# Summing the expert outputs inside each mixture's program, with ScalarE and GpSimd taking the second output

**Trace summary.** The page is one execution under the profiler, slowest core; times in us unless marked ns, Lnnn a source line. Parts: engine busy times, 40 slices in busy tenths (PEclk is TensorE's granted clock), DMA queues, the critical chain, the costliest instruction groups (busy, mean ns, idle before and its releaser), DMA issues. The chain is left out here.

```text
span 1795.0 us, 24967 instructions
## 1 busy us (share of the span) xinstructions
PE 1290.3 (72%) x7424; PEld 1131.0 (63%) x7424; DVE 1147.1 (64%) x3071; ACT 878.3 (49%) x1455; POOL 814.9 (45%) x810
## 2 busy tenths in 40 slices
PE   2599995446656630279989769989955249999957
PEld 2499995334545520268878659888944238888847
DVE  6878885665646636753322497778776567777844
ACT  1388892115646620232222477666621117777736
POOL 1888881777777770000000010122004777777751
PEclk9899996558989975699999899999965559999988
DMA  5499500444646625211010499700003646887728
GB/s 192 109 273 268 132 1 28 136 128 156 193 147 191 192 86 157 67 35 35 24 48 23 119 273 270 167 1 1 1 26 121 214 172 209 259 258 257 250 94 281
DMA packets 243796, 250.96 MB, mean 140 GB/s; under 512 B 18400, under 2 KB 213728, under 8 KB 238048
## 3 DMA queue, kind: packets, MB, share of 16 engines
q1 hardware_dynamic: 224224, 207.59, 42.2%
q0 software_dynamic: 19456, 41.98, 6.6%
HBM read 125.18 MB, written 124.34 MB: 139 GB/s over the span
## 5 line engine op out<-in xcount | busy, mean ns | idle before, releaser
L987 POOL CAST ls_w_hi<-ls_raw 128x256 fp32r<-128x256 f32 (+1 forms) x10 | 6.1, 607 | 453.9 <-DMA ls_raw<-in_WhhT 335.0
L1316 POOL DMA_INDIRECT rows_out<-L1ex_back,L1ex_to x156 | 156.5, 1003 | 54.4 <-issue 46.7
L1316 POOL DMA_INDIRECT rows_out<-L0ex_back,L0ex_to x156 | 155.8, 999 | 47.6 <-issue 45.7
L404 POOL TENSOR_TENSOR att_e<-att_e,att_q 128x1024 f32<-128x1024 f32 x64 | 150.6, 2373 | 31.3 <-ACT att_e L462 31.3
L1309 POOL DMA_INDIRECT rows_in<-L1ex_made,L1ex_pos x128 | 129.2, 1009 | 57.1 <-issue 38.4
L1309 POOL DMA_INDIRECT rows_in<-L0ex_made,L0ex_pos x128 | 126.2, 986 | 58.1 <-issue 38.7
L1461 ACT ACTIVATE L1ex_u<-L1ex_ps,L1ex_wt 128x512 f32<-128x512 f32 x156 | 107.6, 690 | 57.9 <-PE L1ex_ps L1381 50.7
L1381 PE MATMUL L1ex_ps<-L1ex_x_hi,L1ex_wt 128*128 128x512 f32 x312 | 131.1, 421 | 4.1 <-DVE L1ex_x_lo L1597 3.7
L1087 PE MATMUL ls_ps<-gc_y_hi,ls_w_hi 128*128 128x344 f32 (+2 forms) x334 | 111.9, 335 | 28.2 <-ACT ls_go L1020 18.2
L1605 DVE TENSOR_TENSOR L1ex_u_lo<-L1ex_u,L1ex_u_hi 128x512 fp32r<-128x512 f32 x156 | 108.5, 695 | 36.0 <-ACT L1ex_u_hi L1463 30.8
L512 PE MATMUL att_ps<-att_Wh,att_pT 128*128 128x129 f32 x1024 | 126.4, 277 | 2.9 <-ACT att_pT L481 2.9
(11 more groups left out here) (341 smaller groups left out, 3936.6 us busy)
## 6 DMA issues: line engine op xcount, KB each, us to landing
rows_in<-unused_row SPq DMA_DIRECT2D x16, 4224.0 KB, 36.6
L1ex_wt<-split_weights SPq DMA_DIRECT2D x39, 1028.0 KB, 7.1
L0ex_wt<-split_weights SPq DMA_DIRECT2D x39, 516.0 KB, 4.5
L0ex_rows<-rows_in SPq DMA_DIRECT2D x39, 264.0 KB, 2.9
L1ex_rows<-rows_in SPq DMA_DIRECT2D x39, 264.0 KB, 3.4
fo_made<-rows_out SPq DMA_DIRECT2D x16, 512.0 KB, 3.9
gc_adj<-in_adjT SPq DMA_DIRECT2D x16, 512.0 KB, 3.7
split_weights<-L1ex_wt SPq DMA_DIRECT2D x8, 1024.0 KB, 8.0
```

Of the source, the lines that this page charges most:

```text
L404: pool.tensor_tensor(e[i % NE][:, :], e[i % NE][:, :], q[i % NQ][:, :], ALU.add).then_inc(s["e_ready"], 1)
L987: pool.tensor_copy(w_hi[w][:, cols], raw[w][:, cols]).then_inc(s["next_hi"], 1)
L1316: pool.indirect_dma_start(d.made[:, :], bass.IndirectOffsetOnAxis(to[j % NY][:, k:k + 1], 0), back[:, j % NY, k * P:(k + 1) * P], None).th ...
```

**Starting point.**

- median of 3 runs: 1800.74 us
- profiled execution: 1796.75 us, span 1795.0 us
- TensorE clock granted, mean: 0.866 of full speed
- busy: PE, DVE, ACT, POOL: 1290.3, 1147.1, 878.3, 814.9 us
- bytes moved by DMA: 250.96 MB, mean 140 GB/s

**Computes.**

```python
x = x + _L0_gnn_ref(_layernorm(x), adj, ...)
x = x + _L0_ffn_ref(_layernorm(x), ...)      # mixture 0: gelu, H = 256
x = x + _L1_gnn_ref(_layernorm(x), adj, ...)
x = x + _L1_ffn_ref(_layernorm(x), ...)      # mixture 1: relu, H = 512
```

```python
y = w1 * expert[first](row) + w2 * expert[second](row)
```

**Change tried.** Both summing programs are taken out, and their work becomes the last part of the mixture's own program. SyncE waits itself for the scattered results and then loads the pairs, eight buffers deep, into the tensor that had held the normalised rows. In the first mixture VectorE adds the weighted first output into x, ScalarE writes the weighted second output to a buffer, GpSimd adds that buffer into x, and VectorE takes a group's statistics two groups later. In the second mixture the division of the work is that of `stage_combine`, in buffers of the mixture. The weights w1 and w2 become tensors of the mixture. Semaphores are cleared once after the first mixture, and not after the second. (`all_sent_back` waits until all scatters of results have landed.)

```diff
@@ -1124,7 +1124,8 @@
             yield self.rows[first:first + many, :].rearrange("(k p) n -> p k n", p=P), many // P
 
 
-def stage_experts(c, d, w1, w2):
+def stage_mixture(c, d):
+
 
 
     nc = c.nc
@@ -1180,12 +1181,13 @@
         first_slot = sb("first_slot", [P, E])
         reached, reach_at = sb("reached", [P, MOST, E]), sb("reach_at", [P, MOST, E])
         passed, shift, place_f = (sb(n, [P, MOST]) for n in ("passed", "shift", "place_f"))
+        w1, w2 = sb("w1", [P, TILES]), sb("w2", [P, TILES])
         code_of = sb("code_of", [P, SLOTS])
         row_of, wrow_of = sb("row_of", [P, SLOTS], I32), sb("wrow_of", [P, SLOTS], I32)
         t_bias = sb("t_bias", [P, E, 8])
         warm = sb("warm", [P, 1])
 
-        NX, NW, NY, UB = 4, 4, 8, 4
+        NX, NW, NY, UB, NM, NT = 4, 4, 8, 4, 8, 4
         rows = sbs("rows", [P, GT, ROW], n=NX)
         wt = sbs("wt", [P, d.WCOLS], F32R, n=NW)
         x_hi, x_lo = sbs("x_hi", [P, GN], F32R), sbs("x_lo", [P, GN], F32R)
@@ -1202,8 +1204,10 @@
         H_BANK, SCORE_BANK, COUNT_BANK = 0, 2, 4
         s = semaphores(nc, ctx, L, "numbered constants bias_zero bias_copied xn_ready transposed hT_ready routed step gap_ready exp_done row_sums offsets placed "
                        "listed split_hi split_lo biases_out turned x_hi_ready x_lo_ready up u_ready uhi_ready ulo_ready down y_ready y_turned goal_ready to_ready back_ready raw_in0 raw_in1 table_out0 table_out1 "
-                       + " ".join(f"rows_in{i}" for i in range(NX)) + " " + " ".join(f"w_in{i}" for i in range(NW)))
-        s.update({n: nc.alloc_semaphore(f"{L}_{n}") for n in [f"went{i}" for i in range(len(PARTS))] + [f"sent{i}" for i in range(NY)]})
+                       + " ".join(f"rows_in{i}" for i in range(NX)) + " " + " ".join(f"w_in{i}" for i in range(NW))
+                       + " first_in second_in both_in out_ready " + " ".join(f"made_in{i}" for i in range(NM)))
+        s.update({n: nc.alloc_semaphore(f"{L}_{n}") for n in [f"went{i}" for i in range(len(PARTS))] + [f"sent{i}" for i in range(NY)]
+                  + [f"stored{i}" for i in range(NT)]})
         block = ctx.enter_context(nc.Block())
         HALF = E // 2
         sources = (c.ins[f"L{d.layer}_W1"].rearrange("e p h -> p e h"), c.ins[f"L{d.layer}_W2"].rearrange("e p c d -> p e (c d)"))
@@ -1222,6 +1226,20 @@
 
         def bias(j, at, n=1):
             return wt[j % NW][:, d.BIASES + at:d.BIASES + at + n].bitcast(F32)
+
+        pairs = d.made[0:2 * c.T, :].rearrange("(t p k) n -> p t (k n)", p=P, k=2)
+
+        def outputs(g):
+
+            at = g % NM * GT * 2 * P
+            return made[:, :, :].rearrange("p t n -> p (t n)")[:, at:at + GT * 2 * P].rearrange("p (k n) -> p k n", k=GT)
+
+        def output(g, k, which):
+            return outputs(g)[:, k, which * P:(which + 1) * P]
+
+        def all_sent_back(eng):
+            for i in range(NY):
+                eng.wait_ge(s[f"sent{i}"], len(range(i, SLOTS, NY)) * GT * 16)
 
         @block.sync
         def _(sp):
@@ -1272,6 +1290,12 @@
                 sp.wait_ge(s[f"rows_in{i}"], len(range(i, SLOTS, NX)) * 16)
             for i in range(NW):
                 sp.wait_ge(s[f"w_in{i}"], len(range(i, SLOTS, NW)) * 16)
+            all_sent_back(sp)
+            for g in range(c.GROUPS):
+                if g >= NM:
+                    sp.wait_ge(s["first_in"], g - NM + 1)
+                    sp.wait_ge(s["second_in"], g - NM + 1)
+                sp.dma_start(outputs(g), pairs[:, g * GT:(g + 1) * GT, :]).then_inc(s[f"made_in{g % NM}"], 16)
 
         @block.gpsimd
         def _(pool):
@@ -1325,8 +1349,19 @@
                         send(t)
                         t += 1
                 send_back(j)
-            for i in range(NY):
-                pool.wait_ge(s[f"sent{i}"], len(range(i, SLOTS, NY)) * GT * 16)
+            all_sent_back(pool)
+            if affine:
+                for g in range(c.GROUPS):
+                    pool.wait_ge(s["first_in"], g + 1)
+                    pool.wait_ge(s["second_in"], g + 1)
+                    xg = c.x[:, g * GN:(g + 1) * GN]
+                    pool.tensor_tensor(xg, xg, u[2 + g % 2][:, :], ALU.add).then_inc(s["both_in"], 1)
+            else:
+                for g in range(c.GROUPS):
+                    pool.wait_ge(s["out_ready"], g + 1)
+                    pool.dma_start(c.out[:, g * GN:(g + 1) * GN], back[:, g % NT, :]).then_inc(s[f"stored{g % NT}"], 16)
+                for i in range(NT):
+                    pool.wait_ge(s[f"stored{i}"], c.GROUPS // NT * 16)
 
         @block.tensor
         def _(pe):
@@ -1413,6 +1448,22 @@
                         turn_rows(j + 1)
                     if hc == 1 and j >= 2:
                         turn_back(j - 2)
+
+            def turn_sums(g):
+                pe.wait_ge(s["first_in"], g + 1)
+                pe.wait_ge(s["second_in"], g + 1)
+                if g >= 2:
+                    pe.wait_ge(s["out_ready"], g - 1)
+                for k in range(GT):
+                    cs = slice(k * P, (k + 1) * P)
+                    pe.matmul(ps[:, U_BANK + g % 2, cs], u[g % 2][:, cs], c.ident[:, :], start=True, stop=False)
+                    m = pe.matmul(ps[:, U_BANK + g % 2, cs], u[2 + g % 2][:, cs], c.ident[:, :], start=False, stop=True)
+                m.then_inc(s["both_in"], 1)
+
+            if not affine:
+                pe.wait_ge(s["u_ready"], SLOTS * HC)
+                for g in range(c.GROUPS):
+                    turn_sums(g)
 
         @block.scalar
         def _(act):
@@ -1478,6 +1529,29 @@
                         take_rows(j + 1)
                 if j:
                     finish(j - 1)
+
+            def weigh_second(g):
+                act.wait_ge(s[f"made_in{g % NM}"], (g // NM + 1) * 16)
+                if g >= 2:
+                    act.wait_ge(s["both_in"], g - 1)
+                for k in range(GT):
+                    t = g * GT + k
+                    m = act.activation(u[2 + g % 2][:, k * P:(k + 1) * P], output(g, k, 1), ACT.Copy, scale=w2[:, t:t + 1])
+                m.then_inc(s["second_in"], 1)
+
+            def copy_out(g):
+                act.wait_ge(s["both_in"], g + 1)
+                if g >= NT:
+                    act.wait_ge(s[f"stored{g % NT}"], g // NT * 16)
+                act.copy(back[:, g % NT, :], ps[:, U_BANK + g % 2, :]).then_inc(s["out_ready"], 1)
+
+            act.wait_ge(s["ulo_ready"], SLOTS * HC)
+            all_sent_back(act)
+            for g in range(c.GROUPS + 1):
+                if g < c.GROUPS:
+                    weigh_second(g)
+                if g and not affine:
+                    copy_out(g - 1)
 
         @block.vector
         def _(dve):
@@ -1632,143 +1706,23 @@
                 if 1 <= j <= SLOTS:
                     address(j - 1)
 
-
-def stage_fold(c, d, w1, w2):
-
-    nc = c.nc
-    GROUPS, T = c.GROUPS, c.T
-    with ExitStack() as ctx:
-        NY = 4
-        made = [ctx.enter_context(nc.sbuf_tensor(f"fo_made{i}", [P, GT, 2 * P], F32)) for i in range(NY)]
-        s = semaphores(nc, ctx, "fo", "first_in both_in " + " ".join(f"in{i}" for i in range(NY)))
-        block = ctx.enter_context(nc.Block())
-        pairs = d.made[0:2 * T, :].rearrange("(t p k) n -> p t (k n)", p=P, k=2)
-
-        @block.sync
-        def _(sp):
-            for g in range(GROUPS):
-                if g >= NY:
-                    sp.wait_ge(s["both_in"], g - NY + 1)
-                sp.dma_start(made[g % NY][:, :, :], pairs[:, g * GT:(g + 1) * GT, :]).then_inc(s[f"in{g % NY}"], 16)
-
-        @block.vector
-        def _(dve):
-            def add(g, k, part, w):
-                t = g * GT + k
-                xt = c.x[:, t * P:(t + 1) * P]
-                return dve.scalar_tensor_tensor(xt, made[g % NY][:, k, part * P:(part + 1) * P], w[:, t:t + 1], xt, ALU.mult, ALU.add)
-
-            for g in range(GROUPS + 1):
-                if g < GROUPS:
-                    dve.wait_ge(s[f"in{g % NY}"], (g // NY + 1) * 16)
-                    for k in range(GT):
-                        m = add(g, k, 0, w1)
-                    m.then_inc(s["first_in"], 1)
-                if g:
-                    dve.wait_ge(s["both_in"], g)
-                    group_stats(dve, c, g - 1)
-                if g < GROUPS:
-                    dve.wait_ge(s["first_in"], g + 1)
-                    for k in range(GT):
-                        m = add(g, k, 1, w2)
-                    m.then_inc(s["both_in"], 1)
-
-
-def stage_combine(c, d, w1, w2, out):
...
+            def add_first(g):
+                dve.wait_ge(s[f"made_in{g % NM}"], (g // NM + 1) * 16)
+                if not affine and g >= 2:
                     dve.wait_ge(s["both_in"], g - 1)
                 for k in range(GT):
                     t = g * GT + k
+                    xt = c.x[:, t * P:(t + 1) * P]
+                    to_sum = xt if affine else u[g % 2][:, k * P:(k + 1) * P]
```

(25 more changed lines are left out.)

**Predicted.** VectorE was taken to bound the first mixture's sum (busy 46.18 of 47 us) and TensorE the second's. Gains of 7 + 2.5 + 5.5 + 1.5 = 16.5 us took 1800.7 to 1784 us, range 1774 to 1792.

**Outcome.** Run time went down by 0.94%.

The kernel with the change takes 1783.02 us, the median of 5 runs (1782.19 to 1785.10), against 1800.74 us before, 17.7 us less. The ratio estimated from the runs of both is 0.9906 (95% interval 0.9895 to 0.9917); the quotient of the two medians is 0.9902. The profiled execution took 1785.10 us, span 1783.4 us, so it is the longest of the five, while that of before (1796.75 us) was shorter than all the runs in its median.

The account below looks back on a forecast made before the run.

Parts of the forecast that it names:

- The first sum: First mixture's sum: VectorE relieved of half its scaled additions, 2.25 us a group, 39 us for 46, a gain of 7.
- the tail: End of the first mixture's sum, beyond its 16 groups of 2.25 us: taken as 3 us.
- The gap ahead of the first sum: Before the first mixture's loads: 4.5 us saved by not waiting for the program's end, less 2 for clearing after the sum.
- The second mixture: Gap ahead of the second sum and the kernel's end: no clearing left behind at either, 5.5 us saved.
- Eight loads in flight: Second mixture's sum, which stays with TensorE: eight loads in flight instead of four give an estimated 1.5 us.
- The other side: First sum: GpSimd additions stretched to 3.4 us set the pace, 58 us for 46; kernel about 1804 us; chance of slower 0.02.

**Why the prediction held, and where its steps were off.**

The main cause of the measured 17.7 us (14.5 us when it was measured again) is two gains. VectorE sets the pace of the first mixture's sum, and the change takes half of its scaled additions away: that sum fell from 46.31 to 37.70 us, and to 37.59 us when only the division of the work was changed, in the old programs (that kernel took 8.1 us less than before). And the loads no longer wait for a program to end and another to start: from the last scatter to the first load 7.1 us became 1.4 us, in both mixtures. With the merged programs and the old division the gaps were 1.4 us as well and the first sum 46.29 us, so the two gains are separate. Of these 19.9 us, 6.8 us came back behind the sums. The pieces of the two traces add up to 13.5 us, and no piece shows the rest of what the medians differ by. Stretches that the change leaves alone differ by up to 5.2 us from profile to profile, so drift is the likely reason; that is not shown.

- **The first sum.** The forecast was 2.25 us a group, because GpSimd's addition would be stretched beside VectorE (1.2 to 1.7 us for 512 columns), and a gain of 7 us. Measured were 2.28 us a group and a gain of 8.6 us; the tail, what the sum takes beyond its 16 groups, was 1.2 us (37.70 - 16 x 2.28) and not 3. The size was right by the wrong road: GpSimd's addition took 1.26 to 1.30 us in every round, the last one with only statistics beside it too, near half of the 2.37 us for 1024 columns, and it was VectorE that was stretched, four scaled additions from 1.14 to 1.57 us. Without GpSimd's addition they took 1.12 us again and the sum 30.15 us, so the contention costs 7.55 us, nearly half of the 16.16 us that could have been gained. The Trainium skill (SBUF — State Buffer, "SBUF: two separate sides") calls the shared pair of ports an exclusive lock that whichever of the two starts first holds for its whole instruction. The trace agrees: one scaled addition in a group waits (0.78 us for 0.34) until GpSimd has ended, and the other three run at full speed. Which of the two starts first is not always plain: in the second group VectorE's row starts at 686.25 us and GpSimd's at 686.27 us, and it is VectorE that waits, for 1.43 us.

- **The gap ahead of the first sum.** The forecast was 4.5 us saved, less 2 us for the clearing moved behind the sum: 2.5 us net. Measured were 5.66 us saved and 4.25 us given back: 1.4 us net. The step that failed took the clearing as the only thing that moves. Clearing every semaphore twice added 2.0 us, and with VectorE alone adding in the merged program the stretch from the last statistics to the next norm grew by 1.9 us (from 0.75 to 2.65), so it was sized rightly. But 2.35 us more hang on an engine that works until nearly the end of the long program: with the last three groups left to VectorE, the stretch fell from 5.00 to 2.65 us. That run relieved both GpSimd and ScalarE. GpSimd is much the likelier: the next norm starts 6.0 us behind its last work in the changed kernel and 6.1 us without its additions, while the distance from ScalarE's last work went from 9.1 to 8.3 us. The two were not relieved one at a time. It is not the division alone: in a short program of its own, with GpSimd at work until nearly the end, the stretch was 0.78 us.

- **The second mixture.** The forecast was 5.5 us, as no clearing would be left there. The gap gave 5.66 us, but the end of the kernel grew from 4.36 to 6.93 us with no clearing in it at all, so 3.1 us remain. The last store's data was through 1.5 us into the end in both kernels; the time behind it, with no work and no data, grew from 2.8 to 5.4 us. In every profiled kernel with the merged program the end took 6.85 to 6.93 us, and 4.34 to 4.36 us in both with a short program of its own for the last sum. That fits an engine that pays for leaving a long program, as behind the first sum; it was not tried by itself. The Trainium skill (Runtime: NRT & Kernel Launch, "Instruction fetch mechanics") says that a branch to code outside the window already fetched stalls until that code has been loaded. No run here shows such a load in these stretches.

- **Eight loads in flight.** The forecast was 1.5 us in the second sum. It gave 0.3 to 0.4 us (37.30 to 36.86 and 36.99 us), which fits a sum where TensorE is busy for 33.15 of 36.90 us; in the first sum it gave nothing (46.29 us with eight loads and the old division).

- **The other side.** The road to 1804 us was an addition of GpSimd stretched to 3.4 us. It took 1.26 us.

The terms added up to 16.5 us, the measured pieces to 13.5 us: the first sum gave 1.6 us more than forecast, the gap ahead of it 1.1 us less, the second mixture 2.4 us less and the eight loads about 1.1 us less. That 1784 us was so near to 1783.02 us is partly luck: when measured again beside the kernel before, the gain was 14.5 us.

**What to carry to other kernels.**

When work is moved from VectorE to GpSimd, price it by what it does to VectorE: here VectorE's scaled additions, with two inputs in SBUF, waited while GpSimd added (7.55 us in all), and its statistics, with one input, did not, so the latter are the ones to put beside GpSimd's additions. When programs are merged, ask for each engine what comes behind its last work, and not only what stood ahead of the first: here 6.8 of 11.3 us saved in the gaps came back behind the sums. Lay the spans of two traces side by side piece by piece, since stretches that nothing touched can drift by more than a term of the sum.

**What the runs showed of the hardware.**

- GpSimd's addition of two SBUF tensors shuts out VectorE's scaled addition of two SBUF tensors for its remaining time, and took 1264 ns itself in the mean, 1.26 us also where only statistics ran beside it; the statistics, with one input, run beside it unharmed (273 ns, and 274 ns without it).
- Clearing up to 18 semaphores on each of four engines a second time took 2.0 us, an estimated 0.11 us each.
- From the last statistics to the next norm it took 5.0 us behind the long program in which GpSimd and ScalarE work until nearly the end, 2.65 us when GpSimd had been done for 10 us, and 0.78 us behind a short program with the same work and few semaphores to clear.
